# Lengths of the memsets behind the gathers: 320 words in the first stage, 264 in the layers, instead of 224 in both

## What was changed

The memset behind each of the 48 gathers of the first stage writes 320 words per partition, the one behind each tile of the layers 264; both wrote 224. The buffer grows to 320 words.

```diff
-PAUSE = 224
+PAUSE = 264
+HEAD_PAUSE = 320
...
-        slow = sb("slow", [P, 2, PAUSE])
+        slow = sb("slow", [P, 2, HEAD_PAUSE])
...
-            def rest_a_while(G):
+            def rest_a_while(G, words):
 
                 if G % 2 == 0 and G:
                     pool.wait_ge(s_rested, G // 2)
-                done = nc.gpsimd.memset(slow[:, G % 2, :], 0.0)
+                done = nc.gpsimd.memset(slow[:, G % 2, 0:words], 0.0)
                 if G % 2 == 1:
                     done.then_inc(s_rested, 1)
 
@@
                                         ).then_inc(s_fore_row[t // BATCH], 16)
-                rest_a_while(t)
+                rest_a_while(t, HEAD_PAUSE)
@@
                         if G in END_TILES:
-                            rest_a_while(G)
+                            rest_a_while(G, PAUSE)
                             continue
@@
                             gather(L, G % SLOTS, idx[:, t:t + 1], s_row[G % SLOTS])
-                        rest_a_while(G)
+                        rest_a_while(G, PAUSE)
```

## What the kernel has to compute

```python
def rgcn_conv(x, edge_index, edge_type, W, root, bias):
    src, dst = (edge_index[0], edge_index[1])
    out = x @ root + bias
    for r in range(8):
        mask = edge_type == r
        h = x @ W[r]
        msg = jnp.where(mask[:, None], h[src], 0)
        agg = jax.ops.segment_sum(msg, dst, num_segments=N)
        cnt = jax.ops.segment_sum(mask.astype(x.dtype), dst, num_segments=N)
        out = out + agg / jnp.maximum(cnt, 1.0)[:, None]
    return out
...
h = relu(layernorm(x))
x = x + three rgcn layers with relu(h)          # N = 3125 nodes, 128 features
h = relu(layernorm(x))
aggr = segment_sum(h[src], dst)                 # 53125 edges, sorted by dst
g = relu((h + aggr) @ W1 + b1) @ W2 + b2
x = x + batchnorm(g)
```

## Where the time went without the edit

| | before |
|---|---|
| median of 3 runs | 1883.05 us (1879.22 to 1887.9) |
| profiled execution | 1882.7 us, span 1880.3 us |
| PE / PEld busy | 1225.7 us (65%) / 860.8 us (46%) |
| DVE / ACT busy | 855.0 us (45%) / 643.2 us (34%) |
| POOL busy | 1569.7 us (83%) |
| mean granted TensorE clock | 0.631 of full speed |

### One profiled run, no edit

The page is one execution under the profiler, slowest core; times in us unless marked ns, Lnnn a source line. Parts: engine busy times, 40 slices in busy tenths (PEclk is TensorE's granted clock), DMA queues, the critical chain, the costliest instruction groups (busy, mean ns, idle before and its releaser), DMA issues.

```text
span 1880.3 us, 18761 instructions
## 1 busy us (share of the span) xinstructions
PE 1225.7 (65%) x4627; PEld 860.8 (46%) x4627; DVE 855.0 (45%) x3270; ACT 643.2 (34%) x1147; POOL 1569.7 (83%) x2502
## 2 busy tenths in 40 slices
PE   7788664647475775656655657676566665766577
PEld 3365343434354464444444535455444444444454
DVE  5575745553633255665656666561222212121223
ACT  6403200000000366777767777752001111102133
POOL 5877888888888788888888888888888888888881
PEclk9997755655555655656565655565567576757688
DMA  7732332323322311212222222231111111111111
GB/s 253 245 97 87 103 105 80 114 72 92 103 83 68 98 43 46 90 45 80 55 69 67 68 69 65 70 99 45 47 46 46 47 47 45 47 46 47 46 46 46
DMA packets 70011, 144.26 MB, mean 77 GB/s; under 512 B 23487, under 2 KB 37048, under 8 KB 69896
## 3 DMA queue, kind: packets, MB, share of 16 engines
q0 software_dynamic: 39840, 81.67, 16.7%
q1 hardware_dynamic: 29624, 60.67, 9.0%
q10 hardware_dynamic: 432, 0.64, 0.1%
HBM read 100.23 MB, written 42.67 MB: 76 GB/s over the span
## 4 chain that ended last, share of the span: by engine, by line
POOL 38%; PE 25%; issue 18%; another core or an unknown queue 8%; DVE 4%; ACT 4%; DMA 2%; DVEq 0%; SPq 0%; ACTq 0%; POOLq 0%
POOL rows L1248 29%; POOL slow L1233 9%; PE ps_agg L561 7%; PE ps_a L648 6%; PE ps_h L530 5%; DVE early L1059 2%; ACT scratch L845 2%; DMA rows<-h_table,idx 2%; PE ps_agg L616 1%; PE ps_a L579 1%; PE ps_agg L539 1%; PE ps_h L668 1%; DVE sel L963 1%; PE ps_a L668 1%
## 5 line engine op out<-in xcount | busy, mean ns | idle before, releaser
L1248 POOL DMA_INDIRECT rows<-h_table,idx x1175 | 1121.2, 954 | 240.9 <-issue 194.8
L561 PE MATMUL ps_agg<-sel,rows 128*128 128x64 f32 (+14 forms) x2764 | 688.8, 368 | 322.7 <-DMA rows<-h_table,idx 291.6
L561 PEld LDWEIGHTS ps_agg<-sel,rows 128*128 128x128 f32 x2764 | 633.4, 288 | 521.3 <-DMA rows<-h_table,idx 329.7
L963 DVE TENSOR_SCALAR sel<-iota,early,norm 128x64 f32<-128x64 f32 x1178 | 377.1, 362 | 489.1 <-PE ps_agg L561 305.9
L1233 POOL MEMSET slow<- 128x224 f32 x1248 | 380.0, 305 | 0.8
L648 PE MATMUL ps_a<-scratch 128*128 128x300 bf16 x416 | 164.9, 397 | 217.0 <-issue 124.0
L1059 DVE TENSOR_TENSOR early<-ps_a,early 128x300 f32 x416 | 196.3, 472 | 230.5 <-PE ps_a L648 134.7
L845 ACT ACTIVATE scratch<-scratch,ones 128x300 bf16<-128x300 f32 x416 | 222.2, 534 | 134.3 <-PE ps_a L648 76.3
L530 PE MATMUL ps_h<-w_all,xT 128*128 128x512 f32 x300 | 212.9, 821 | 34.4 <-issue 20.2
L851 ACT ACTIVATE scratch<-iota,code_lo 128x300 f32<-128x300 f32 x416 | 226.5, 545 | 12.5
L941 DVE TENSOR_SCALAR_CACHE_REDUCE agg_s<-scratch,key_f 128x256 bf16<-128x256 int16 x416 | 192.4, 471 | 9.7 <-issue 9.7
(11 more groups left out here) (158 smaller groups left out, 766.6 us busy)
## 6 DMA issues: line engine op xcount, KB each, us to landing
h_table<-stage SPq DMA_DIRECT2D x65, 512.0 KB
rows<-h_table,idx POOLq DMA_INDIRECT x1175
scratch<-key_rows SPq DMA_DIRECT2D x26, 544.0 KB
h_table<-scratch SPq DMA_DIRECT2D x10, 512.0 KB
x_rows<-in_x SPq DMA_DIRECT2D x6, 256.0 KB, 6.3
w_all<-in_W SPq DMA_DIRECT2D x3, 512.0 KB, 6.1
x_table<-early SPq DMA_DIRECT2D x6, 256.0 KB, 2.3
out<-early SPq DMA_DIRECT2D x6, 256.0 KB
```

What stands on the lines that cost most here:

```text
L561: mm = nc.tensor.matmul(sums_of(L, k)[:, at:at + width], mine, sel[edges, G % SELS, in_window:in_window + width], start=False, stop=(t == ...
L963: done = nc.vector.tensor_scalar(mine, here, dst, weight, ALU.is_equal, ALU.mult)
L1248: pool.indirect_dma_start(rows[:, slot, :], None, table, bass.IndirectOffsetOnAxis(ap=column, axis=0)).then_inc(landed, 16)
```

## A guess before measuring

The prediction took GpSimd's gathers, at 1.42 us a tile, to bound most of the layers. Free-running stretches +24.5 us, middle layer +6, turns and start 0 to 2 and first stage nothing gave +31 us: 1913 us, range 1896 to 1926.

## Measured

The kernel needs nearly the same time, 0.19% more.

| | before | after |
|---|---|---|
| median of 34 runs each | 1885.85 us (1879.18 to 1896.53) | 1888.92 us (1885.14 to 1895.67) |
| ratio | | 1.0019, 95% interval 1.001 to 1.0027 |
| profiled execution, span | 1880.3 us | 1887.8 us |

The forecast was 1913 us; the kernel became 3 us slower, not 30. The profiled pair is 7.5 us apart, 4 us more than the medians.

What follows compares the result with a forecast made beforehand.

Steps and rivals of the forecast that it cites:

- the sum of 31 us: Whole kernel: added time from the free-running stretches (24.5 us), middle layer (6 us), and turns and start (0 to 2 us).
- the price of a word: GpSimd's memsets: each word costs 0.92 ns, so 40 more words cost 37 ns and 96 more 88 ns.
- Turns and start of layer 0: Layer turns and the start: GpSimd waits there anyhow, so longer memsets add only about 0 to 2 us.
- The stretches at 1.418 us have no wait left to give: 200 to 600 and 1300 to 1700 us: GpSimd runs freely, so about 662 gathers pay 37 ns each, 24.5 us.
- Middle layer: 700 to 1200 us: 344 gathers cost 12.7 us more; GpSimd's 12 us of waits swallow perhaps half, leaving 6 us.
- The first stage was taken to be neutral: Head: 48 longer memsets add 4.2 us, against GpSimd's 4.2 us wait for the first table; net nothing.
- The rival that the prediction named and doubted: All stages: 47 us of GpSimd waits, slack carried between stages, take the whole 44 us; 1883 us (within 0.5%: chance 0.07).

## Afterwards

### Why the prediction was wrong

The main cause: GpSimd's pace was so near to what the other engines let through that most of the longer memsets only filled its pauses. With 224 words GpSimd's own cycle was 1.42 us, and the mean distance of its gathers 1.43 us in layer 0 and 1.46 us in the middle layer. The longer memset lifts the cycle by 33 ns to 1.45 us, 40 us over the layers' gathers. In the traces GpSimd's idle time beyond its issue fell from 52 to 15 us, and the layers became 7.6 us longer; the medians moved by 3 us. With 64 words in the layers the kernel took 1.0013 of the time before, with 264 words 1.0014 (the first stage at 224 in both), and only with 344 words 1.0267. So the time is flat over 64, 224 and 264 words; where between 264 and 344 words the rise begins was not measured.

Of the sum of 31 us, the price of a word was nearly right (within 10%) and three terms of what is paid were too high:

- **The price of a word.** The prediction took 0.92 ns a word and 37 ns for 40 words; the memset went from 305 to 338 ns, 0.83 ns a word, 40 us over the layers' 1197 gathers.
- **Turns and start of layer 0: 0 to 2 us forecast, 10.3 us given back in the traces.** This is the largest miss. The prediction had seen that GpSimd waits there anyhow, but not that the waits would shrink by more than the memsets grew: the stretch behind layer 0's start became 3.8 us shorter and the first layer turn 6.5 us. The first is seen again on the further chips (52 us with 264 words, 53 to 56 us with 224). The second is within what this turn varies by from trace to trace, 50 to 57 us, so part of it may be chance.
- **"The stretches at 1.418 us have no wait left to give" failed too.** It rested on 141 gathers in each 200 us, a count that is good to 0.7% where the question was one of 2.6%. The start times of gathers with the same number give 1.430 us in layer 0 and 1.435 us in layer 2, against 1.452 and 1.461 us after the change. These two stretches were to pay 24.5 us; in the traces they paid 7.3 + 9.6 = 16.9 us for more gathers (722 instead of 662). GpSimd set the pace there most of the time, as predicted: its pauses were only 1.1% of the one stretch and 1.4% of the other, against a price of 2.3%. But they weren't nothing, and about half of them were filled. With the longer memsets in these two layers alone the kernel became 0.22% slower (0.06 to 0.38%), 4 us, turns included.
- **Middle layer, +6 us forecast, +1.0 us in the traces.** The mechanism was right: other engines pace it at 1.46 us, and TensorE hardly waited for rows there (4.0 us of 500). Half was forecast to be swallowed and it was nearly all. With the longer memsets in this layer alone the kernel took 0.9996 of the time before (0.9971 to 1.0022).
- **The first stage was taken to be neutral.** It is on the chip where the forecast was made, as far as the traces show: layer 0 starts at 95.3 us before and at 95.6 us after, because the 48 longer cycles of GpSimd (1.50 us each) now end just where the table used to be ready. On two other chips it isn't: there layer 0 started at 106.1 to 106.6 us with 224 words and at 95.4 us with 320. The longer memsets of the first stage alone took 0.6% off (0.36 to 0.84%), and the whole change made the kernel 0.75% faster (0.52 to 0.98%) on one of them. That the first chip lacks this gain because its table is not late with 224 words is shown by one trace of before only.
- **The rival that the prediction named and doubted** (the 47 us of waits take the whole 44 us, time 1883 us) was nearly what happened. Its picture of waits as a store carried between stages is not shown. With 20 tiles of lead instead of 12 most of the waits came back elsewhere and the kernel was 0.5% slower (0.14 to 0.84%), so more room does not save them. In the middle layer they fit the difference of two mean paces. In layers 0 and 2 they don't: TensorE waited for rows 130 us from 200 to 600 us while GpSimd paused 4 us for it, so there the pauses look like single holdups of the others; this was not followed up.

What stays open is what holds the other engines up. In the middle layer TensorE was busy 304 of 500 us before the change, 0.88 us for each of the 344 tiles, and yet needed 1.46 us a tile. The traces show stalls of TensorE and VectorE with no release behind them, which come with closely spaced gathers in the first stage (gone with 320 words) and in layer 0 (22 of 295 pairs of VectorE's instructions with 64 words, none with 224 or more at 12 tiles of lead). With 64 words the others may thus have been slowed by GpSimd itself; the flat time has this second reading, and no run separates it from a pace that is the others' own. That GpSimd's work causes the stalls is shown for the first stage, where the length of its memset alone decides whether they come; through what it holds the others up was not tried. The Trainium skill ("SBUF — State Buffer", section "SBUF: two separate sides") says that among the engines only VectorE and GpSimd share a port pair and that TensorE and ScalarE never wait on anyone. TensorE stood still in the same stretches, 13.7 against 2.7 us, but that doesn't speak against the rule: each of its matmuls there waits, by the program, until VectorE or ScalarE has emptied its bank, so that a delay of VectorE is handed on to it. No run here tests the rule.

### What to carry to other kernels

An engine with an 83% busy share and hardly any visible wait can still be held back by others: compare its own cycle with the start-to-start time over hundreds of tiles, not with counts in short windows. In layer 0 a longer delay in such an engine cost next to nothing below the others' pace (1.438 us a tile with 64 words, 1.444 with 224) and its full length above it (from 264 to 344 words 65 ns of 68). The same edit moved the time by +0.2% on one chip and by -0.75% on another, so a gain of this size belongs to the chip as much as to the kernel until it is measured on more than one.

### What was unexpected of the hardware

- VectorE's reduction and the reading of its accumulator, 0.40 us apart in its own queue, were mostly 0.7 us and more apart 7 to 10 times of 64 with a GpSimd cycle of 1.42 us in the first stage, and 0 times of 72 with 1.50 us. TensorE's unexplained idle time there fell from 13.7 to 2.7 us with it.
- More lead for the gathers (20 tiles for 12) made the kernel slower by 0.5%.
- The Trainium skill ("Perfetto Trace Analysis", section "GPSIMD Engine Instruction") advises to time GpSimd by the spacing of starts and not by reported durations. Here the durations were good in the layers: with the issue they gave 1.42 us, and the commonest spacing was 1.415 us. The mean spacing of 1.43 to 1.46 us was larger by GpSimd's pauses, and that difference, which no duration shows, decided the case.
